# A four-layer image block on eight cores: the first layer's collections of head sums move from SyncE's queue to GpSimd's, with GpSimd's table work cut into six parts between them

## The chip, the cores and the metric

One Trainium2 chip, all eight cores, each with one image of the batch and without exchange between them. The metric is the device time of the slowest core in microseconds.

## The reference

The input x has the shape 8 x 32 x 32 x 192. Four layers follow one another, each on a group-normed x (32 groups of 6 channels) and added to x:

```
x = x + L0(gn(x))   # A: attention, 12 heads of 16, rotary embedding, all 1024 tokens
x = x + L1(gn(x))   # B: selective scan in four directions, with convolution and gate
x = x + L2(gn(x))   # C: attention with decomposed relative position bias
x = x + L3(gn(x))   # D: neighbourhood attention, window 7 x 7
```

In the attention of L0:

```
attn = softmax(einsum('bhqd,bhkd->bhqk', q * SCALE, k))
out = einsum('bhqk,bhkd->bhqd', attn, v)
return einsum('bhwc,cd->bhwd', out, proj_w) + proj_b
```

## The kernel before, in words

Channels lie on 96 partitions in two halves, tokens (1024) in the free dimension. The engines run four layers A, B, C, D one after the other, each engine with its own program, and semaphores between them.

**An attention layer.** A head is cut into 8 steps (STEPS; 4 in D) of 128 tokens. TensorE computes the scores of step n (L788), VectorE their row maxima (mx, L1126), and 13 steps later (LEAD) TensorE computes the transposed scores again with the maxima taken off (L818); ScalarE exponentiates them (pt, L991) and TensorE sums the values (L848) for all of a head into PSUM (px). The 17th row of each head's sums is the softmax denominator. ScalarE copies the finished sums of head h to os[h % 2] (`outputs`, L1001). Heads 0 to 11 follow one another without a break.

**Collection.** os holds the head's sums in four quarters of partitions; `collect(nc, eng, m, L, h)` brings them to their places by five DMAs: one for the denominators (dn, L1222) and four for the sums (oc, L1226). Before the change, in layer A, SyncE issues it, at the step where `left == 2` in `attn_sync`, and with one semaphore for even and one for odd heads (o_in). In layers C and D GpSimd issues it (`attn_pool`), with one semaphore for all heads (o_in_pool), and so with a wait ahead of each collection for the landing of the one before (L1219). Who waits for a collection: ScalarE, before it writes os for head h (for that of head h - 2); VectorE's `reciprocal(c)` (L1145), for the last two of the six heads of half c. From the reciprocal follow TensorE's spread (L725), the products with oc (L1153), the projection (L732) and the residual sums (L1165). The half of heads 0 to 5 gets its reciprocal and products some 8 steps after its last head; that of heads 6 to 11 at the end of the layer.

**SyncE in layer A.** `attn_sync` walks through the steps in order. At each second step from the tenth it issues one of the later loads (`late_loads`, needed by GpSimd's set-up and by the layers C and D, and `scan_loads`); at `left == 0` it waits for TensorE and loads q and k of the head four further on (L1278, L1279); at n = 8h + 9 it waits for nm and sends head h's maxima into the rows of qs (L1286, from head 2 on); at `left == 2` it collects.

**GpSimd in layer A.** It clears rows of qs and ks, then `set_up` waits for all 23 late loads (L1737) and makes: hot, spread and far from their float32 inputs (L1738 to L1742), the scaling of weights of layer C (L1744, L1745), and two tables of relative positions, relh and relw, as three bf16 terms in bands of rows. For each table a loop runs twice over a copy to bf16 (L1751), a product with lorows (L1753) and a subtraction in the form of a sum (L1755), each behind a drain, and a last copy closes it (L1757). After the last drain it raises the semaphore set_up.

**The seam between A and B.** `scan_vector` takes the layer's statistics (L420), moments (L427 to L431), variance (L436 to L440) and the norm (L446), and then waits for set_up, ahead of the copy to wdt (L1570); the wait is also what keeps the tiles of the scan, which lie where the inputs of the tables lay, from being written before GpSimd is done. Small operations up to L1581 follow, and then L1586 waits for ScalarE's pad (L1474), which comes from TensorE's L1355 on the normed xn. TensorE waits for set_up too, ahead of its projection of u, about 19 us later. GpSimd's next work after set_up is in the scan (L1707).

Of the kernel before, what the change touches and what calls it, by code (L numbers as in the profile page):

```python
# [13 lines left out]
ALU = mybir.AluOpType  # L14
# [4 lines left out]
H, W, C = 32, 32, 192  # L19
N = H * W  # L20
NH, HD = 12, 16
# [12 lines left out]
ATTN = ("A", "C", "D")  # L34
# [44 lines left out]
OUT_IN = {"A": 16 * (1 + QT), "C": 16 * (1 + QT), "D": 16 * 2 * NHF}  # L79
# [55 lines left out]
class NormSignals:  # L135


    def __init__(self, sem):
        self.stats = sem("stats")
        self.stat_sums = sem("stat_sums")  # L140
        self.sums_used = sem("sums_used")
        self.var = sem("var")
        self.rstd = sem("rstd")
        self.xn = sem("xn")


class HeadSignals:


    def __init__(self, sem):  # L150
        self.stored = [sem(f"stored{i}") for i in range(2)]
        self.heads = [sem(f"heads{i}") for i in range(NBUF)]
        self.nm_in = [sem(f"nm_in{i}") for i in range(2)]
        self.o_in = [sem(f"o_in{i}") for i in range(2)]
        self.o_in_pool = sem("o_in_pool")


# [326 lines left out]
def total_steps(L):  # L484

    return NH * STEPS[L]
# [37 lines left out]
def steps_in(plan):  # L524

    return range(min(plan), max(plan) + 1)
# [18 lines left out]
def stored_before(L):  # L545

    return STORE_OUT * NC * ATTN.index(L)
# [6 lines left out]

def collected_before(L):

    return sum(OUT_IN[K] for K in ATTN[1:ATTN.index(L)]) * NH


def collected(m, L, h):  # L560

    if L == "A":
        return m.h.o_in[h % 2], OUT_IN[L] * (h // 2 + 1)
    return m.h.o_in_pool, collected_before(L) + OUT_IN[L] * (h + 1)


# [6 lines left out]
def maxima_ready(L, n):  # L573

    return n % STEPS[L] == 1 and STEPS[L] <= n <= total_steps(L) + 1
# [637 lines left out]
def collect(nc, eng, m, L, h):  # L1213

    s = m.s[L]
    c, i = divmod(h, HC)
    landed, _ = collected(m, L, h)
    if L != "A" and (L, h) != ("C", 0):
        eng.wait_ge(landed, collected_before(L) + OUT_IN[L] * h)  # L1219
    eng.wait_ge(s.os, h + 1)  # L1220
    if L != "D":
        eng.dma_start(m.dn[c][NT * i:NT * (i + 1), :],  # L1222
                     m.os[h % 2][HD::32, :].rearrange("q (t n) -> q t n", n=P)).then_inc(landed, 16)
        for q in range(QT):
            o = m.os[h % 2][32 * q:32 * q + HD, :]
            eng.dma_start(m.oc[HD * i:HD * (i + 1), c, q * QF:(q + 1) * QF], o).then_inc(landed, 16)  # L1226
        return
    for f in range(NHF):
        total_row = m.sum[h % 2][32 * f + HD:32 * f + HD + 1, :].rearrange("r (t n) -> r t n", t=NT // 2)
        rows = slice(NT * i + NT // 2 * f, NT * i + NT // 2 * (f + 1))  # L1230
        eng.dma_start(m.dn[c][rows, :], total_row).then_inc(landed, 16)  # L1231
    for f in range(NHF):
        o = m.sum[h % 2][32 * f:32 * f + HD, :]
        eng.dma_start(m.oc[HD * i:HD * (i + 1), c, f * HF:(f + 1) * HF], o).then_inc(landed, 16)
# [8 lines left out]
def attn_sync(nc, sp, m, L, later=()):  # L1243
    s = m.s[L]
    steps, total, lead = STEPS[L], total_steps(L), LEAD[L]
    plan = agenda(L)

    def store(i):

        which, c = JOBS[i]  # L1250
        rows = slice(c * CP, (c + 1) * CP)
        for p, r in COPIES[which]:
            sp.wait_ge((s.hi, s.lo)[p], i + 1)
            part = (m.hi, m.lo)[p][i % 2][:].bitcast(F32)
            sp.dma_start(m.qkd[which, r, rows, :], part).then_inc(m.h.stored[i % 2], 16)

    def part_store(c):

        rows = slice(c * CP, (c + 1) * CP)
        sp.wait_ge(s.part_lo, c + 1)  # L1260
        r = 0
        for n in THREE:
            sp.dma_start(m.qbd[r:r + n, rows, :].rearrange("p r n -> r p n"),
                         m.part[c][:, 0:n, :]).then_inc(s.parts_out, 16)
            r += n

    def load(h):


        u, row = h % NBUF, h * HD  # L1270
        rows = slice(row, row + HD)
        for i in range(2):
            sp.wait_ge(m.h.stored[i], stored_before(L) + STORE_OUT * (h // HC + 1))
        if L == "C":
            sp.wait_ge(s.parts_out, PARTS_OUT * (h // HC + 1))
            sp.dma_start(m.qb[u][:], m.qbd[:, rows, :]).then_inc(m.h.heads[u], 16)
        q, k = m.qs[u].bitcast(F32), m.ks[u].bitcast(F32)
        sp.dma_start(q[ROW_Q:ROW_M, :], m.qkd[0, :, rows, :]).then_inc(m.h.heads[u], 16)  # L1278
        sp.dma_start(k[ROW_Q:ROW_M, :], m.qkd[1, :, rows, :]).then_inc(m.h.heads[u], 16)  # L1279

    def maxima(h):

        sp.wait_ge(s.nm, h + 1)
        for r in range(MR):
            dst, src = m.qs[h % NBUF][ROW_M + r:ROW_M + r + 1, :].bitcast(F32), m.nm[h % 2][:, r, :].bitcast(F32)
            sp.dma_start(dst.rearrange("r (t n) -> r t n", t=NT), src).then_inc(m.h.nm_in[h % 2], 16)  # L1286

    for n in steps_in(plan):
        for kind, i in plan.get(n, []):
            if kind == "store":  # L1290
                store(i)
            if kind == "part_store":
                part_store(i)
            if (kind, i) == (("part_store", 0) if L == "C" else ("store", 1)):
                for h in range(NBUF):
                    load(h)
        if n >= LATER_AT and n % 2 == 0 and (n - LATER_AT) // 2 < len(later):
            dst, src, arrived = later[(n - LATER_AT) // 2]
            sp.dma_start(dst, src).then_inc(arrived, 16)
        h, left = divmod(n - lead, steps)  # L1300
        if left == 0 and 1 <= h and h - 1 + NBUF < NH:
            sp.wait_ge(s.st_ps, 2 * steps * h)
            load(h - 1 + NBUF)
        if maxima_ready(L, n) and n // steps - 1 >= EARLY_MAXIMA:
            maxima(n // steps - 1)
        if L == "A" and left == 2 and 1 <= h <= NH:
            collect(nc, sp, m, L, h - 1)

# [386 lines left out]
def scan_pool(nc, pool, m):  # L1697

    s = m.s["B"]
    for i in range(TILES - 1):  # L1700
        k, j = divmod(i, NG)
        if j == 0:
            pool.wait_ge(s.crep, NHF * (k + 1))
        pool.wait_ge(s.h, i + 1)
        if i >= HCS:
            pool.wait_ge(s.y, NHF * ((i - HCS) // BANDS + 1))
        nc.gpsimd.tensor_tensor(m.hc[i % HCS][:], m.hs[i % HSS][:], m.crep[k % 2][:], ALU.mult).then_inc(s.hc, 1)  # L1707
        if k + 1 < KD and j == 3:
            pool.wait_ge(s.ln, k + 2)
            nc.gpsimd.tensor_tensor(m.t0[:], m.t0[:], m.t1[:], ALU.subtract)  # L1710
        if k + 1 < KD and j == 4:
            nc.gpsimd.drain()
            nc.gpsimd.tensor_tensor(m.du[:], m.du[:], m.t0[:], ALU.subtract).then_inc(s.tail, 1)
# [21 lines left out]
def set_up(nc, pool, m):  # L1735

    pool.wait_ge(m.late_in, LATE_IN)  # L1737
    nc.gpsimd.tensor_copy(m.hot[0:POS, :], m.hot_in[:]).then_inc(m.hot_set, 1)  # L1738
    nc.gpsimd.memset(m.hot[POS:WIDE, :].bitcast(F32), 0.0)
    nc.gpsimd.drain()  # L1740
    nc.gpsimd.tensor_copy(m.spread[:], m.spread_in[:])
    nc.gpsimd.tensor_copy(m.far[:], m.far_in[:])  # L1742

    nc.gpsimd.tensor_scalar(m.w["C"].qkb[:, 2:4], m.w["C"].qkb[:, 2:4], HD ** -0.5, None, ALU.mult)  # L1744
    nc.gpsimd.tensor_scalar(m.w["C"].qkv[:, :, C:2 * C], m.w["C"].qkv[:, :, C:2 * C], HD ** -0.5, None, ALU.mult)  # L1745
    nc.gpsimd.drain()

    for i, rel in enumerate((m.relh, m.relw)):
        v = m.rel_in[i][:]
        for step in range(2):  # L1750
            nc.gpsimd.tensor_copy(rel[:], v)  # L1751
            nc.gpsimd.drain()
            nc.gpsimd.tensor_scalar(m.rel_t, rel[:], m.lorows[:, step:step + 1], None, ALU.mult)  # L1753
            nc.gpsimd.drain()
            nc.gpsimd.tensor_tensor(v, v, m.rel_t, ALU.add)  # L1755
            nc.gpsimd.drain()
        nc.gpsimd.tensor_copy(rel[:], v)  # L1757
    nc.gpsimd.drain().then_inc(m.set_up, 1)


# [29 lines left out]
def build(nc, d, out):  # L1790
    ctx = ExitStack()
    nc.disable_value_cache = True
    with ctx:
        m = allocate(nc, ctx)
# [63 lines left out]
        @block.gpsimd  # L1858
        def _(pool):

            for rows in (*m.qs, *m.ks):
                nc.gpsimd.memset(rows[0:POS, :].bitcast(F32), 0.0).then_inc(m.pos_zero, 1)
            set_up(nc, pool, m)
            scan_pool(nc, pool, m)
            rest_pool(nc, pool, m)
            attn_pool(nc, pool, m, "C")
            attn_pool(nc, pool, m, "D")
# [57 lines left out]
```

## Time and profile before

| | us |
|---|---|
| median of 3 runs | 977.98 |
| lowest and highest of them | 976.76 and 990.91 |
| the profiled execution | 981.83 |
| its span on the slowest core (2) | 980.0 |
| spans of the eight cores | 971.6 to 980.0 |
| mean granted TensorE clock of the cores | 0.888 to 0.895 |

The rows below come from core 2 of the profiled execution. Times are us from the first instruction; the execution's own time is 1.83 us longer than the span. PE is TensorE, DVE VectorE, ACT ScalarE, POOL GpSimd, SPq the instructions by which SyncE issues DMAs. A row of a timeline has its start, its length, engine, line and operation, what is written and read, and in brackets how long the engine had been idle and which event ended that. Layer A lasts to about 246 us, B to about 528, C to about 826.

### The profile page before, as it was taken

Reading aid. Unit: us, or ns where it says so; the run is one execution under the profiler, and the core shown is the slowest. Engines: PE = TensorE matmul, PEld = TensorE weight load, DVE = VectorE, ACT = ScalarE, POOL = GpSimd, SP = SyncE. Lnnn points to the kernel's source line nnn. Section 1 sums busy time; section 2 is a strip of 40 time slices with the busy share of each in tenths; the row PEclk is TensorE's granted clock in tenths of the full one; section 3 lists DMA queues with packets and bytes.
Section 4 is the critical chain, followed back from the end, with each engine's and each line's share of the span. In section 5 each row is a group of like instructions: output and inputs, shape, how many; then the busy total and the mean of one; then the engine's idle time right before and its main releaser. Section 6 shows DMA issues by size and latency. Waiting matters only on the chain.

```text
span 980.0 us, 12074 instructions; the slowest of 8 cores (971.6 to 980.0 us)
## 1 busy us (share of the span) xinstructions
PE 834.2 (85%) x4686; PEld 430.0 (44%) x4686; DVE 608.9 (62%) x579; ACT 422.6 (43%) x718; POOL 226.6 (23%) x197
## 2 busy tenths in 40 slices
PE   6779999999956576784788589999999999778898
PEld 2445555544323222222213356666666643433443
DVE  3776777732748898899965386666666604344542
ACT  1316776762235343343212315555546550235551
POOL 3000009300006476584621000111211111002231
PEclk8959999999985788796899759999999999969989
DMA  4361222000015455454541450101100002431201
GB/s 101 118 190 33 71 76 67 24 7 7 0 51 125 124 124 140 120 123 125 131 74 40 161 187 25 32 29 47 38 29 29 5 8 45 146 128 59 63 25 38
DMA packets 29160, 72.60 MB, mean 74 GB/s; under 512 B 7632, under 2 KB 10744, under 8 KB 29104
## 3 DMA queue, kind: packets, MB, share of 16 engines
q1 hardware_dynamic: 25008, 68.53, 25.3%
q0 software_dynamic: 3456, 1.68, 0.8%
q10 hardware_dynamic: 640, 1.62, 0.5%
q8 instruction: 37, 0.61, 0.3%
q14 instruction: 19, 0.16, 0.1%
HBM read 48.00 MB, written 18.87 MB: 68 GB/s over the span
## 4 chain that ended last, share of the span: by engine, by line
PE 32%; DMA 9%; DVE 5%; ACT 2%; issue 1%; POOL 1%; SPq 1%; ACTq 0%; DVEq 0%; POOLq 0%
PE ring L818 7%; PE ring L788 5%; PE px L848 5%; PE ring L823 4%; DMA oc<-os 3%; PE ring L765 3%; DMA ks<-qk_split 3%; PE px L857 2%; PE ring L732 1%; DVE mx L1126 1%; PE px L1394 1%; DMA dts<-dt_rows 1%; PE ring L675 1%; PE ring L725 1%; POOL dn L1231 1%
## 5 line engine op out<-in xcount | busy, mean ns | idle before, releaser
L1126 DVE TENSOR_REDUCE mx<-ring 128x1 f32<-128x1024 f32 (+1 forms) x240 | 265.5, 1139 | 134.9 <-PE ring L788 134.5
L991 ACT ACTIVATE pt<-ring 128x512 f32<-128x512 f32 (+1 forms) x480 | 249.8, 571 | 153.4 <-PE ring L818 86.2
L818 PE MATMUL ring<-qs,ks 114*128 114x512 f32 (+1 forms) x480 | 186.1, 433 | 13.1 <-DMA qs<-nm 7.0
L788 PE MATMUL ring<-ks,qs 112*128 112x512 f32 (+1 forms) x480 | 153.7, 436 | 24.5 <-issue 12.5
L1707 POOL TENSOR_TENSOR hc<-hs,crep 128x1024 f32<-128x1024 f32 x47 | 114.5, 2440 | 195.1 <-DVE hs L1655 188.8
L1380 PE MATMUL ring<-duh,spread 96*128 96x512 f32 x192 | 79.2, 548 | 74.0 <-DVE hs L1655 68.0
L788 PEld LDWEIGHTS ring<-ks,qs 112*128 112x128 f32 x480 | 93.9, 212 | 79.5 <-issue 37.3
L1655 DVE TENSOR_TENSOR_SCAN hs<-dts,ring 128x1024 f32<-128x1024 f32 x48 | 109.7, 2286 | 28.9 <-ACT dts L1536 26.7
L818 PEld LDWEIGHTS ring<-qs,ks 114*128 114x128 f32 x480 | 87.8, 194 | 88.5 <-ACT pt L991 61.9
L848 PE MATMUL px<-pt,vo 128*32 128x256 f32 x1536 | 103.6, 387 | 0.0
L1380 PEld LDWEIGHTS ring<-duh,spread 96*128 96x128 f32 x192 | 43.2, 244 | 133.7 <-DVE hs L1655 102.2
L1536 ACT ACTIVATE dts<-dts,arow 128x1024 f32<-128x1024 f32 x48 | 54.4, 1146 | 93.5 <-DMA dts<-dt_rows 93.5
L823 PE MATMUL ring<-rl,hot 96*128 96x512 f32 x192 | 77.0, 401 | 0.0
L1222 POOL DMA_DIRECT2D dn<-os x12 | 7.3, 609 | 256.2 <-ACT os L1001 256.2
L1394 PE MATMUL px<-hc,fold 128*32 128x512 f32 x192 | 61.8, 962 | 0.0
L1641 DVE TENSOR_TENSOR ring<-ring,brep 128x1024 f32<-128x1024 f32 x48 | 58.0, 1209 | 4.8 <-PE ring L1380 4.8
L848 PEld LDWEIGHTS px<-pt,vo 128*32 128x32 f32 x1536 | 40.4, 110 | 45.5 <-issue 28.6
L1111 DVE TENSOR_TENSOR rl<-ring,qs 32x1024 fp32r<-32x1024 f32 x24 | 29.1, 1213 | 34.7 <-ACT qs L965 34.6
L1145 DVE RECIPROCAL rdn<-dn 48x128 f32<-48x128 f32 x6 | 5.7, 943 | 60.9 <-DMA oc<-os 60.9
L857 PE MATMUL px<-pt,vo 128*32 128x384 f32 (+1 forms) x240 | 43.3, 462 | 0.0
L1231 POOL DMA_DIRECT2D dn<-os x24 | 12.1, 507 | 127.8 <-DVE os L1139 105.2
L965 ACT ACTIVATE qs<-ring 32x1024 fp32r<-32x1024 f32 x24 | 24.3, 1014 | 39.3 <-PE ring L765 39.3
(179 smaller groups left out, 779.0 us busy)
## 6 DMA issues: line engine op xcount, KB each, us to landing
dts<-dt_rows SPq DMA_DIRECT2D x48, 512.0 KB
qk_split<-hi SPq DMA_DIRECT2D x24, 384.0 KB, 4.8
qs<-qk_split SPq DMA_DIRECT2D x36, 192.0 KB
ks<-qk_split SPq DMA_DIRECT2D x36, 192.0 KB
qk_split<-lo SPq DMA_DIRECT2D x12, 384.0 KB, 9.7
qb<-q_parts SPq DMA_DIRECT2D x12, 192.0 KB
dt_rows<-xn ACTq DMA_DIRECT2D x4, 384.0 KB, 3.0
q_parts<-part SPq DMA_DIRECT2D x2, 576.0 KB, 5.7
```

Of the source, the lines that this page charges most:

```text
L788: last = nc.tensor.matmul(out[:, f * HF:f * HF + nk], qs[0:ROW_M, t * P:(t + 1) * P], ks[0:ROW_M, k0:k0 + nk], start=True, stop=True)
L818: last = nc.tensor.matmul(m.wps[:, f, 0:nq], ks[0:ROWS, t * P:(t + 1) * P], qs[0:ROWS, q0:q0 + nq], start=True, stop=L != "C")
L823: last = nc.tensor.matmul(m.wps[:, f, 0:nq], m.hot[:, t * P:(t + 1) * P], m.rl[h % NBUF][:, q0:q0 + nq], start=False, stop=True)
L848: last = nc.tensor.matmul(m.px[32 * q:32 * q + 32, h % 2, 0:QF], v, pt[:, q * QF:(q + 1) * QF], start=t == 0, stop=t == NT - 1, skip_group ...
L857: last = nc.tensor.matmul(m.px[32 * g:32 * g + 32, h % 2, lo - f * HF:hi - f * HF], m.vo[:, t, VW * h:VW * h + VC], pt[:, lo - q0:hi - q0] ...
L991: nc.scalar.activation(m.pt[g % PTB][:, f * nq:(f + 1) * nq], m.wps[:, f, 0:nq], ACT.Exp, scale=1.0 if L == "C" else HD ** -0.5).then_inc( ...
L1126: nc.vector.tensor_reduce(out, ps, AX.X, ALU.max).then_inc(s.mx_used, 1)
L1380: last = nc.tensor.matmul(m.s2[:, i % 2, f * HF:(f + 1) * HF], m.spread[:, ORDER[j], :], m.duh[k % 2][:, part, f * HF:(f + 1) * HF], start ...
L1394: return nc.tensor.matmul(m.px[32 * band:32 * (band + 1), f, :], m.fold[:, v, :], rhs, start=False, stop=t >= TILES - BANDS, skip_group_ch ...
L1641: nc.vector.tensor_tensor(m.s2[:, i % 2, :], m.s2[:, i % 2, :], m.brep[k % 2][:], ALU.mult).then_inc(s.bt, 1)
L1655: nc.vector.tensor_tensor_scan(m.hs[i % HSS][:], m.dts[i % DTS][:], m.s2[:, i % 2, :], 0.0, ALU.mult, ALU.add).then_inc(s.h, 1)
L1707: nc.gpsimd.tensor_tensor(m.hc[i % HCS][:], m.hs[i % HSS][:], m.crep[k % 2][:], ALU.mult).then_inc(s.hc, 1)
```

## The change

All collections of layer A are issued by GpSimd, with o_in_pool as in C and D; the semaphores o_in go, and C's first collection gets the wait for the one before too. GpSimd's program for layer A is a new function `first_pool`: it goes through the twelve heads, collects each, and does a part of the old `set_up` behind heads 6 (the copies), 7 (the scales) and 8 to 11 (one turn of a table's loop each, with the closing copy behind the second turn). The semaphore set_up is raised after head 11's part. The instructions of the table work are the same as before; each turn now starts with a drain. SyncE keeps all else in its order.

```diff
@@ class HeadSignals
-        self.o_in = [sem(f"o_in{i}") for i in range(2)]
         self.o_in_pool = sem("o_in_pool")
@@
 def collected_before(L):
 
-    return sum(OUT_IN[K] for K in ATTN[1:ATTN.index(L)]) * NH
+    return sum(OUT_IN[K] for K in ATTN[:ATTN.index(L)]) * NH
 
 def collected(m, L, h):
 
-    if L == "A":
-        return m.h.o_in[h % 2], OUT_IN[L] * (h // 2 + 1)
     return m.h.o_in_pool, collected_before(L) + OUT_IN[L] * (h + 1)
@@ def collect
-    if L != "A" and (L, h) != ("C", 0):
+    if (L, h) != ("A", 0):
         eng.wait_ge(landed, collected_before(L) + OUT_IN[L] * h)
@@ def attn_sync
-        if L == "A" and left == 2 and 1 <= h <= NH:
-            collect(nc, sp, m, L, h - 1)
@@ def set_up
     nc.gpsimd.tensor_copy(m.spread[:], m.spread_in[:])
     nc.gpsimd.tensor_copy(m.far[:], m.far_in[:])
 
+
+def set_up_scales(nc, m):
+
     nc.gpsimd.tensor_scalar(m.w["C"].qkb[:, 2:4], m.w["C"].qkb[:, 2:4], HD ** -0.5, None, ALU.mult)
     nc.gpsimd.tensor_scalar(m.w["C"].qkv[:, :, C:2 * C], m.w["C"].qkv[:, :, C:2 * C], HD ** -0.5, None, ALU.mult)
+
+
+def set_up_table(nc, m, i, step):
+
+    rel, v = (m.relh, m.relw)[i], m.rel_in[i][:]
     nc.gpsimd.drain()
-
-    for i, rel in enumerate((m.relh, m.relw)):
-        v = m.rel_in[i][:]
-        for step in range(2):
-            nc.gpsimd.tensor_copy(rel[:], v)
-            nc.gpsimd.drain()
-            nc.gpsimd.tensor_scalar(m.rel_t, rel[:], m.lorows[:, step:step + 1], None, ALU.mult)
-            nc.gpsimd.drain()
-            nc.gpsimd.tensor_tensor(v, v, m.rel_t, ALU.add)
-            nc.gpsimd.drain()
+    nc.gpsimd.tensor_copy(rel[:], v)
+    nc.gpsimd.drain()
+    nc.gpsimd.tensor_scalar(m.rel_t, rel[:], m.lorows[:, step:step + 1], None, ALU.mult)
+    nc.gpsimd.drain()
+    nc.gpsimd.tensor_tensor(v, v, m.rel_t, ALU.add)
+    nc.gpsimd.drain()
+    if step == 1:
         nc.gpsimd.tensor_copy(rel[:], v)
+
+
+def first_pool(nc, pool, m):
+
+    for h in range(NH):
+        collect(nc, pool, m, "A", h)
+        if h == 6:
+            set_up(nc, pool, m)
+        if h == 7:
+            set_up_scales(nc, m)
+        if h >= 8:
+            set_up_table(nc, m, (h - 8) // 2, h % 2)
     nc.gpsimd.drain().then_inc(m.set_up, 1)
@@ gpsimd's program
-            set_up(nc, pool, m)
+            first_pool(nc, pool, m)
             scan_pool(nc, pool, m)
```

## Rows read from the trace of the kernel before

**Rows 1.** The page's head and TensorE's row: busy us, share, instructions.

```profile
span 980.0 us, 12074 instructions; the slowest of 8 cores (971.6 to 980.0 us)
...
PE 834.2 (85%) x4686; PEld 430.0 (44%) x4686; DVE 608.9 (62%) x579; ACT 422.6 (43%) x718; POOL 226.6 (23%) x197
```

**Rows 2.** SyncE's own waits, 88 to 236 us: total, times, longest.

```profile
SPq L1222 <- ACT os L1001: 47.4, 12, 9.2
SPq L1286 <- DVE nm L1131: 15.1, 10, 4.1
SPq L1278 <- PE ring L818: 6.6, 7, 1.0
```

**Rows 3.** Timeline of SyncE's issues: collections of heads 5, 6, 9, 10, 11.

```profile
151.96 0.62 SPq L1222 DMA_DIRECT2D dn<-os  x1
152.62 2.47 SPq L1226 DMA_DIRECT2D oc<-os  x4
...
164.77 0.61 SPq L1222 DMA_DIRECT2D dn<-os  x1
...
206.00 0.58 SPq L1222 DMA_DIRECT2D dn<-os  x1
...
218.78 0.59 SPq L1222 DMA_DIRECT2D dn<-os  x1
...
231.94 0.59 SPq L1222 DMA_DIRECT2D dn<-os  x1
232.58 2.41 SPq L1226 DMA_DIRECT2D oc<-os  x4
```

**Rows 4.** Timeline of the seam between A and B, ScalarE and VectorE.

```profile
231.53 0.38 ACT L1001 ACTIVATE os<-px 128x256 f32<-128x256 f32 x1 [3.55 <-PE px L848]
...
236.28 0.94 DVE L1145 RECIPROCAL rdn<-dn 48x128 f32<-48x128 f32 x1 [26.13 <-DMA oc<-os]
...
240.39 1.61 DVE L1165 SCALAR_TENSOR_TENSOR x<-ring,proj_bA,x 96x512 f32<-96x512 f32 x2 [0.34 <-PE ring L732]
241.92 0.68 DVE L420 BATCH_NORM_STATS2 gn<-x 96x6 f32<-96x512 f32 x1
...
246.22 0.16 DVE L429 TENSOR_TENSOR gt<-mv 96x2 f32<-96x2 f32 x1
...
249.76 0.55 DVE L1570 COPY wdt<-px 96x384 f32<-96x384 f32 x1
...
254.66 0.81 DVE L1586 TENSOR_SCALAR t<-pad,convw,convb 96x1024 f32<-96x1024 f32 x1 [3.64 <-ACT pad L1474]
```

**Rows 5.** Timeline of GpSimd's set-up: its start and the second table.

```profile
144.99 1.03 POOL L1738 CAST hot<-hot_in 64x1024 fp32r<-64x1024 f32 x1 [137.07 <-DMA proj_wD<-in_proj_wD]
...
165.60 1.04 POOL L1751 CAST relw<-rel_in 96x1024 bf16<-96x1024 f32 x1
...
172.31 1.03 POOL L1751 CAST relw<-rel_in 96x1024 bf16<-96x1024 f32 x1
...
179.02 1.04 POOL L1757 CAST relw<-rel_in 96x1024 bf16<-96x1024 f32 x1
```

**Rows 6.** Timeline of the end of layer C, where GpSimd collects the last head.

```profile
811.74 0.38 ACT L1001 ACTIVATE os<-px 128x256 f32<-128x256 f32 x1 [3.78 <-PE px L848]
812.70 0.59 POOL L1222 DMA_DIRECT2D dn<-os  x1 [12.27 <-ACT os L1001]
813.28 1.92 POOL L1226 DMA_DIRECT2D oc<-os  x4
816.40 0.94 DVE L1145 RECIPROCAL rdn<-dn 48x128 f32<-48x128 f32 x1 [28.88 <-DMA oc<-os]
```

**Rows 7.** Scan: line L1613 (ns min/median/max), and one of it beside GpSimd.

```profile
L1613 DVE SCALAR_TENSOR_TENSOR xn<-t,xn x4: 1222/3429/3472, 278.7 to 438.2; 96x1024 f32<-96x1024 f32 x4
...
329.99 2.36 POOL L1707 TENSOR_TENSOR hc<-hs,crep 128x1024 f32<-128x1024 f32 x1 [1.81 <-DVE hs L1655]
330.01 3.42 DVE L1613 SCALAR_TENSOR_TENSOR xn<-t,xn 96x1024 f32<-96x1024 f32 x1
```

## The prediction, made before the change was run

> **What bounds the kernel now.** I read the head of the page first, then the DMA queue's own waits in the first layer, then the timelines of SyncE and GpSimd there, and last the seam between the first layer and the scan. The page gives a span of 980.0 us on the slowest core, the others down to 971.6 us, with TensorE busy in 85% of it [rows 1]. The execution took 981.83 us, 1.83 us more than its span, and lies 3.85 us above the median of the three timed runs (977.98 us).
>
> What the reader is to see for this change is the state of the queue that is relieved. In the first layer SyncE waits for work in each of the three kinds of issue that it has: 12 times of 12 for ScalarE's os ahead of a collection, 10 times for VectorE's nm ahead of the maxima, 7 times for TensorE ahead of a head's load [rows 2]. A queue that always waits for its producers is never the late one: nothing of this stage starts later because a collection stood ahead of it. The pace of the stage is the same with GpSimd at work and without. From the collection of 151.96 to that of 164.77 is 12.81 us, with GpSimd in its table work all through; from 206.00 to 218.78 is 12.78 us, with GpSimd idle [rows 3]. So in the stretch in which collections and table work are dealt out anew neither of them holds the end.
>
> The place where they could is the seam. VectorE's reciprocal of the second half of the heads waits for the last collection (26.13 us idle, released by a DMA oc<-os), and every later step of the layer hangs on it [rows 4]. Some 13 us further on VectorE waits for set_up, ahead of L1570. Before the change that wait is met at once, as GpSimd is done at 180.06 us (179.02 + 1.04) [rows 5].
>
> **The change part by part.**
>
> SyncE loses 12 collections of five issues: 0.58 to 0.62 us for the dn one and 2.41 to 2.47 us for four oc ones in the rows shown [rows 3]. That is about 3.05 us of issuing for each head, behind a wait of 3.95 us (47.4 / 12) [rows 2]. Loads of later weights that stood behind a collection start sooner, by at most the 7.0 us of both. Their takers are GpSimd's set-up and the scan. The set-up found them landed at 144.99 us [rows 5] and now starts behind the seventh collection, at about 164.77 + 3.08 = 168 us; the scan starts far later. I take 0 for this, as all three kinds of issue end on their producers [rows 2].
>
> The last collection moves from SyncE to GpSimd. SyncE starts 0.03 us after os ends (231.53 + 0.38 = 231.91, start at 231.94) and has issued all five at 234.99 (232.58 + 2.41); the reciprocal starts at 236.28, 4.37 us after os ended [rows 3, 4]. How GpSimd does the same work is seen at the end of the third layer: os ends at 812.12 (811.74 + 0.38), the first issue starts 0.58 us later, the fifth is out at 815.20 (813.28 + 1.92), and the reciprocal starts at 816.40, 4.28 us after os ended [rows 6]. It starts later and issues faster, which evens out: 4.28 - 4.37 = -0.09 us. A bound from above: a late start and SyncE's own pace together, 0.58 + 3.05 + 1.29 (236.28 - 234.99) = 4.92, or +0.55 us; from below: SyncE's start with GpSimd's pace, 0.03 + 2.50 + 1.20 = 3.73, or -0.64 us. I take the row of the same work, -0.09.
>
> The Trainium skill, DMA: Bandwidth & Descriptors, section Specifications, gives about 1 us to the first byte for a DMA issued by GpSimd and 0.6 us for one of SyncE or ScalarE. By that page the seam would grow by 0.4 us, where the two rows of this kernel make it shrink by 0.09; the rows decide, and by either it is far below what can be measured.
>
> The collections ahead of the last are needed two heads later by ScalarE, and by the first reciprocal (heads 4 and 5, whose order with respect to GpSimd's work is free, since set_up now stands behind head 6). One head lasts 12.8 us; the longest stretch of GpSimd work between two collections, collection and wait included, is 3.08 + 7.75 = 10.8 us. So each collection finds GpSimd free about 2 us before its os, and its result lands more than 20 us ahead of ScalarE's wait. The added wait for the collection before, ahead of each, is for DMAs issued a head ago. Behind it on GpSimd there are only the five issues and a piece. All this costs 0. If the 2 us of cover were gone, a collection would be late by the excess, still under ScalarE's 20.
>
> The table work itself: a piece without the closing copy takes 6.71 us (165.60 to 172.31), one with it 7.75 us (172.31 to 180.06) [rows 5]. Five of the six parts (the copies of set_up behind head 6, the scales behind head 7, three table pieces behind heads 8 to 10) stand between collections. The first layer's heads ran at the same pace beside the same instructions [rows 3]; cost 0, and nothing is given back where they stood before.
>
> The last piece is the one that moves onto the seam. GpSimd has issued the last collection 3.08 us after os ended, by the third layer's rows [rows 6]; in the first layer that is 231.91 + 3.08 = 234.99. The piece adds a drain (under 0.2) and 7.75, then another drain: set_up rises at about 243.1 us. VectorE comes to its wait at 249.76 [rows 4], 6.7 us later. And that wait has cover of its own: the small operations behind it end at 251.02 (254.66 - 3.64), and VectorE then sits idle 3.64 us for ScalarE's pad [rows 4]. So the end moves only from a piece that is 6.7 + 3.6 = 10.3 us late. Cost 0.
>
> What the last piece does to VectorE beside it needs a second look. In the scan L1613, which reads two SBUF tensors, takes 1.22 us at least and 3.43 us in the median of 4; one that started at 330.01 beside a GpSimd operation of 329.99 took 3.42 us [rows 7]. So operations of that kind do wait for GpSimd here, 2.2 us each. From 235 to 243 us VectorE has the reciprocal, two oc products, the four residual sums and statistics; each reads one large SBUF tensor, the other operand comes from PSUM (L1165: x<-ring,proj_bA,x) [rows 4]. The first that reads two is L429 at 246.22, 3.1 us after the piece's end [rows 4]. The oc products beside the earlier table work are part of the head pace. I take 0; the bound below is 0 as well, the bound above is GpSimd's whole work in that stretch, 7.75 us, if every operation had to take turns with it.
>
> The Trainium skill speaks against the change just there: GPSIMD Engine Reference, section 8. Key points, says that GpSimd shares its SBUF interfaces with VectorE and that instructions with two SBUF inputs, or in a 2-port mode, meet contention. L1613 agrees with it. By that rule the seam costs nothing as long as the piece ends before L429, since none of the operations beside it has two SBUF tensors.
>
> Two semaphores go and one wait of the third layer is added, on a count long reached: 0.
>
> The sum: 981.83 - 0.09 = 981.74 us for the profiled execution, or 977.98 - 0.09 = 977.9 us against the median.
>
> **The rivals.**
>
> *The last piece holds the seam (slower).* One mechanism: GpSimd's last piece runs beside the residual sums and statistics, they take turns at the shared interface, and the seam stretches. For it: 2.2 us on L1613 [rows 7]. Against it: the operands above, and the head pace of 12.81 beside table work. It decides from the first operation that has to wait; one of them gives +2.2, all of GpSimd's work +7.75. A late piece through other causes costs nothing up to 10.3 us and one for one after. Time: 977.9 + 2.2 to 977.9 + 7.8, so 980 to 986 us. It doesn't reach 2%, which is 19.6 us here; for that the piece would have to end near 273 us, 30 us late, and nothing in these rows is that long.
>
> *SyncE's queue was holding something (faster).* With its collections gone, maxima and loads would go out sooner. For it: it issues 3.05 us of collection in each head. Against it: every maxima issue waited for nm in [rows 2], so the collection had ended by then. If nonetheless each of the ten later heads gained as much as GpSimd's dearer start is apart from SyncE's, 0.58 us, it would be 5.8 us: 972 us.
>
> *The clock, or the core that is slowest, falls out otherwise.* The eight cores run the same program and differ by 8.4 us (971.6 to 980.0) [rows 1]. A shift at the seam changes what is drawn there. It gives about half of that to either side: 974 to 982 us.
>
> *It doesn't do what it says.* The piece's first drain could wait for the landing of the collection's DMAs. Landing is seen at the reciprocal, 1.2 us after the last issue (816.40 - 815.20) [rows 6]; each part would be later by 1.2 us, within the 2 us between heads and the 6.7 us at the seam: 977.9 us. It is no case of its own in time and shares the forecast's chance.
>
> **How the numbers follow.** The forecast, the waiting drains included, gets 0.72, the draw of the slowest core beyond 2 us 0.13, the seam held 0.11, the queue relieved 0.04. The predicted time is the likeliest case's, 977.9 us. The low end takes in most of the draw of cores below (974) and part of the gain of the queue: 972. The high end takes in the draw above and the seam held at the full length of the piece: 986. A measurement of this kernel tells about 2% from no change, 958 to 997 us. No case reaches either end; for what I have not thought of I leave 0.01 faster and 0.02 slower, and 0.97 within.
>
> **What would show it.** Right: GpSimd's collections start 0.5 to 0.6 us after each os; heads still 12.8 us apart; the reciprocal at the seam 4.2 to 4.5 us after os ends; the last relw copy ends 8 us after the last issue, at about 243 us; L1570 follows norm's apply with no idle time; the residual sums at 0.80 us each (1.61 for two) as before [rows 4]. Wrong: idle time ahead of L1570 with GpSimd as releaser; L1165 or L420 (0.68 us [rows 4]) much longer; an os or rdn later against its head; or SyncE's loads and maxima earlier against their heads together with a pace under 12.7 us. A changed stretch after 284 us with an unchanged seam would speak for the clock, not for the change.

## The result, and the profile after

The changed kernel takes 983.7 us in the median of 20 runs (979.52 to 1037.02), the kernel before 978.33 us in as many beside it (974.86 to 990.91). The ratio is 1.004, 95% interval 1.0022 to 1.0058: slower by 0.4%, inside what 2% calls the same, and inside the stated range of 972 to 986, but not the 977.9 us of the forecast. Some executions find the cores of a die at a lower clock and take longer, as the one of 1037.02 us and the profiled one of e9 below; ratios and mean spans leave them out. The cores of these twenty runs of the kernel before are not on record one by one, but those of a later batch (beside e1 to e4) are: averaged over eight cores and all runs of a kernel, a core's span is 972.5 us (±0.3, standard errors here and below) before and 975.8 us (±0.4) after, and the granted TensorE clock 0.8912 and 0.8890. The change run in that later batch, e2, gives 975.9 us (±0.3). The profiled execution took 985.52 us.

The head of the page after and its list of DMA queues (packets, bytes in MB, share):

```profile
span 983.7 us, 12089 instructions; the slowest of 8 cores (972.3 to 983.7 us)
...
q1 hardware_dynamic: 23328, 67.69, 24.6%
q0 software_dynamic: 5376, 2.52, 1.0%
q10 hardware_dynamic: 640, 1.62, 0.5%
```

The kernel before has here:

```profile
q1 hardware_dynamic: 25008, 68.53, 25.3%
q0 software_dynamic: 3456, 1.68, 0.8%
q10 hardware_dynamic: 640, 1.62, 0.5%
```

The queue q1, SyncE's, has 1680 packets fewer: 60 DMAs, 28 packets each on average. ScalarE's DMAs go through another queue, q10: its 12 maxima issues of 4 KB and four issues of 384 KB make up the 1.62 MB. It carries the same 640 packets before and after. q0 is GpSimd's.

The waits of SyncE after, from 80 to 240 us, which answer to [rows 2]; the wait for os is gone with the collections, the others stay (in the same stretch before, the one for TensorE had 29.3 us in 8 times):

```profile
SPq L1283 <- DVE nm L1128: 76.1, 10, 10.7
SPq L1275 <- PE ring L815: 27.9, 8, 22.2
```

The seam after, on core 7, answers to [rows 4] (three line numbers less; start, length, engine, line, operation, idle time before it and who ended that):

```profile
230.01 0.38 ACT L998 ACTIVATE os<-px 128x256 f32<-128x256 f32 x1 [3.55 <-PE px L845]
...
230.99 0.63 POOL L1219 DMA_DIRECT2D dn<-os  x1 [2.59 <-ACT os L998]
...
231.62 1.92 POOL L1223 DMA_DIRECT2D oc<-os  x4
...
234.78 0.94 DVE L1142 RECIPROCAL rdn<-dn 48x128 f32<-48x128 f32 x1 [26.15 <-DMA oc<-os]
235.03 1.03 POOL L1750 CAST relw<-rel_in 96x1024 bf16<-96x1024 f32 x1 [1.49 <-issue]
...
238.90 1.60 DVE L1162 SCALAR_TENSOR_TENSOR x<-ring,proj_bA,x 96x512 f32<-96x512 f32 x2 [0.34 <-PE ring L729]
...
241.70 1.03 POOL L1757 CAST relw<-rel_in 96x1024 bf16<-96x1024 f32 x1
...
246.81 1.53 DVE L445 TENSOR_SCALAR xn<-x,gs,gr 96x1024 f32<-96x1024 f32 x2 [0.64 <-ACT gr L453]
...
248.26 0.55 DVE L1565 COPY wdt<-px 96x384 f32<-96x384 f32 x1
```

The reader is to see that nothing moved here. os ends at 230.39, the reciprocal starts 4.39 us later (4.37 before), the residual sums take 1.60 us for two (1.61 before), and the first operation behind the wait for set_up, L1565, has no idle time ahead of it. The first layer as a whole has not changed either: from the first os to the twelfth are 143.98 us before and 143.97 after, mean of the eight cores. The loss is not in the layer that was edited. It comes in later ones.

Where, the start of the third and of the fourth layer tells. SyncE's issues at the start of the third layer (length is the time that the issue holds the engine), before:

```profile
557.09 2.57 SPq L1276 DMA_DIRECT2D qb<-q_parts  x1
559.71 2.30 SPq L1278 DMA_DIRECT2D qs<-qk_split  x1
562.05 1.23 SPq L1279 DMA_DIRECT2D ks<-qk_split  x1
```

and after:

```profile
554.53 0.75 SPq L1273 DMA_DIRECT2D qb<-q_parts  x1
555.32 4.78 SPq L1275 DMA_DIRECT2D qs<-qk_split  x1
560.47 0.90 SPq L1276 DMA_DIRECT2D ks<-qk_split  x1
```

The same three DMAs, issued in the same order: 2.57, 2.30, 1.23 has become 0.75, 4.78, 0.90. The length of the qs issue differs little among the eight cores or the runs of a kernel: 2.30 to 2.34 us in every profile whose SyncE issues as many DMAs as before, 4.57 to 4.97 us in those of e2 and e4, and 4.67 to 4.78 us in the one of the change. At the start of the fourth layer, the stores of the split operands, ScalarE's two maxima issues and the first scores of TensorE that need them, before:

```profile
856.13 1.22 SPq L1255 DMA_DIRECT2D qk_split<-lo  x1
857.39 2.32 SPq L1255 DMA_DIRECT2D qk_split<-hi  x2
859.75 1.06 SPq L1255 DMA_DIRECT2D qk_split<-lo  x1
...
861.38 1.49 ACTq L982 DMA_DIRECT2D qs<-nm  x2
...
867.06 1.01 PE L818 MATMUL ring<-qs,ks 114*128 114x384 f32 x2 [2.45 <-DMA qs<-nm]
```

and after:

```profile
855.13 0.42 SPq L1252 DMA_DIRECT2D qk_split<-lo  x1
855.60 2.74 SPq L1252 DMA_DIRECT2D qk_split<-hi  x2
858.38 1.53 SPq L1252 DMA_DIRECT2D qk_split<-lo  x1
...
859.74 2.36 ACTq L979 DMA_DIRECT2D qs<-nm  x2
...
866.33 1.01 PE L815 MATMUL ring<-qs,ks 114*128 114x384 f32 x2 [3.35 <-DMA qs<-nm]
```

ScalarE needs 2.36 us for the two issues instead of 1.49, and TensorE waits 3.35 us instead of 2.45: 0.9 us on these two cores. Over 24 cores with either pattern (before, e1 and e3 against the change, e2 and e4) the time between VectorE's ninth maximum of this layer and its tenth grows by 0.73 us (±0.08); the tenth waits for scores that TensorE computes behind the ones shown. The third layer's start costs nothing that shows: the three issues with the gaps between them take 6.8 us instead of 6.2, but VectorE is as far behind at 700 us as at 545 (0.6 us).

Why ScalarE's issue grows is open. Its own queue has taken the same DMAs in both kernels; what differs is SyncE's burst just ahead of it.

The rest of the 3.3 us that a core loses on average comes in smaller parts, which I took from VectorE's operations in order, averaged over the cores of the same three profiles of each side (whose ends lie 2.3 us apart). Up to the input of the scan the two are level (-0.15 us); in the scan, at 385 and 460 us, the changed one is 0.8 and 1.1 us behind, at the start of the fourth layer 0.7, at 882 us 1.5 and at 933 us 2.5. The scan's part cannot be told from the scatter between profiles of one kernel. The fourth layer's has a row of its own, the granted clock from 870 to 960 us, mean of eight cores: 0.954, 0.966, 0.974, 0.961 and 0.954 in the five profiles with the pattern of before (before, e1, e3, e5, e6), 0.936, 0.953, 0.954, 0.939, 0.954 and 0.943 in the six with that of after (the change, e2, e4, e10, e11, e7). That is 0.962 against 0.946, so 1.6% of some 83 us of TensorE, an estimated 1.3 us; the two groups touch at 0.954, and VectorE's operations show 0.9 us between 882 us and the end. The window of core 0, before and after (the clock is the third number from the right):

```profile
870.00:960.00 90.00, 83.46 (x442) 36.94 (x442) 42.00 (x63) 49.38 (x114) 22.89 (x47) 0.98 0.15 46
```

```profile
870.00:960.00 90.00, 83.23 (x434) 37.24 (x431) 41.95 (x62) 49.06 (x113) 21.93 (x44) 0.93 0.16 47
```

### The profile page after: what moved, and what is told of

Read it like the earlier page. It is cut to its first block, busy times and chain, and to the rows that moved or that the text cites. A ratio compares the mean times of both kernels' runs of the same rounds, so it can differ in the third digit from the quotient of the medians.

```text
span 983.7 us, 12089 instructions; the slowest of 8 cores (972.3 to 983.7 us)
## 1 busy us (share of the span) xinstructions
PE 842.6 (86%) x4686; PEld 434.4 (44%) x4686; DVE 608.8 (62%) x579; ACT 423.1 (43%) x718; POOL 256.5 (26%) x257
## 3 DMA queue, kind: packets, MB, share of 16 engines
q1 hardware_dynamic: 23328, 67.69, 24.6%
q10 hardware_dynamic: 640, 1.62, 0.5%
## 4 chain that ended last, share of the span: by engine, by line
PE 34%; DMA 9%; DVE 5%; ACT 2%; issue 1%; SPq 1%; POOL 1%; ACTq 0%; DVEq 0%; POOLq 0%
PE ring L815 7%; PE ring L785 6%; DMA ks<-qk_split 5%; PE px L845 5%; PE ring L820 4%; PE ring L762 3%; PE px L854 3%; DMA dts<-dt_rows 2%; DVE mx L1123 1%; PE px L1389 1%; PE ring L729 1%; PE ring L672 1%; DMA oc<-os 1%; DVE hs L1650 1%; PE ring L722 1%
## 5 line engine op out<-in xcount | busy, mean ns | idle before, releaser
L1375 PE MATMUL ring<-duh,spread 96*128 96x512 f32 x192 | 81.9, 565 | 67.2 <-DVE hs L1650 61.1
L1219 POOL DMA_DIRECT2D dn<-os x24 | 14.7, 610 | 418.3 <-ACT os L998 418.3
L1389 PE MATMUL px<-hc,fold 128*32 128x512 f32 x192 | 63.8, 1012 | 0.0
L1228 POOL DMA_DIRECT2D dn<-os x24 | 12.0, 506 | 134.9 <-DVE os L1136 129.2
L1223 POOL DMA_DIRECT2D oc<-os x96 | 45.9, 485 | 0.2 <-issue 0.2
```

The source lines that it names most:

```text
L1375: last = nc.tensor.matmul(m.s2[:, i % 2, f * HF:(f + 1) * HF], m.spread[:, ORDER[j], :], m.duh[k % 2][:, part, f * HF:(f + 1) * HF], start ...
L1389: return nc.tensor.matmul(m.px[32 * band:32 * (band + 1), f, :], m.fold[:, v, :], rhs, start=False, stop=t >= TILES - BANDS, skip_group_ch ...
```

## The experiments

Four explanations stood after the result. *Queue*: what matters is that SyncE's queue has taken 60 DMAs fewer, because the lengths of issues in later bursts depend on how many it has taken before. *Placement*: the table work beside VectorE, or the last piece at the seam, costs the time. The third was that GpSimd's own DMAs cost, the fourth a draw of the cores. The runs together, so that the text under each can be short (the ratio is to the kernel before, run beside it on the same chip; span is the mean over cores and runs, against 971.9 to 972.5 us for before; third layer is the length in us of the qs issue that took 2.30 above, fourth layer that of the second of ScalarE's two, wait VectorE's, as told above, from the start of the one maximum to the start of the next, 0.82 us of it the maximum's own; each the mean of the eight cores; DMAs is the number that SyncE's queue takes, against before):

| run | DMAs | ratio, 95% interval | span | third layer | fourth layer | wait |
|---|---|---|---|---|---|---|
| before | 0 | | 972.5 | 2.30 | 0.85 | 4.15 |
| e1 before again | 0 | 0.9997, 0.9977 to 1.0016 | 972.8 | 2.30 | 0.78 | 4.05 |
| e2 change again | -60 | 1.0036, 1.0012 to 1.0061 | 975.9 | 4.68 | 1.52 | 4.73 |
| e3 parts alone | 0 | 0.9994, 0.9974 to 1.0013 | 971.3 | 2.30 | 0.77 | 4.01 |
| e4 collections alone | -60 | 1.0023, 1.0004 to 1.0042 | 975.0 | 4.77 | 1.58 | 4.95 |
| e5 SyncE issues kept | 0 | 1.0005, 0.9982 to 1.0028 | 973.9 | 2.30 | 0.78 | 4.12 |
| e6 GpSimd issues added | 0 | 1.0009, 0.9986 to 1.0031 | 973.6 | 2.30 | 0.74 | 3.95 |
| e7 SyncE issues twice | +60 | 1.0088, 1.0058 to 1.0119 | 980.3 | 4.60 | 1.53 | 4.70 |
| e8 issues kept, half | -30 | 1.0013, 0.9990 to 1.0036 | 973.0 | 2.31 | 1.05 | 4.32 |
| e9 issues kept, tiny | 0 | 1.0008, 0.9989 to 1.0027 | 973.5 | 2.30 | 0.75 | |
| e10 one head earlier | -60 | 1.0036, 1.0008 to 1.0065 | 975.0 | 4.67 | 1.48 | 5.08 |
| e11 late last part | -60 | 1.0060, 1.0032 to 1.0088 | 978.9 | 4.66 | 1.49 | 4.94 |
| e12 issues kept, nine | -15 | 1.0023, 1.0002 to 1.0044 | 974.6 | 2.45 | 1.02 | 4.20 |

**e1 and e2, both kernels again, unchanged.**

> The kernel before, unchanged, compared with itself. If a median of this kernel can be off by 0.4% through the draw of the cores' clocks alone, this ratio may lie 0.3 to 0.5% from 1 (3 to 5 us) in either direction. If the 0.4% of the change is an effect of its own, this run gives 1.000 within about 0.15%, 977 to 980 us.

> The changed kernel, unchanged, on the same chip as the run before it. Theory 1 (the change costs by itself, in the scan and after it, where the profiled cores showed a lower TensorE clock): ratio 1.003 to 1.006, 981 to 984 us. Theory 2 (chance): as likely below as above the kernel before, ratio 0.997 to 1.003.

The kernel before repeats at 0.9997, the change at 1.0036. Both measurements of the change leave 1 outside their intervals; a draw it is not.

**e3, the parts without the collections.** SyncE collects as before, GpSimd's table work is dealt out behind os as in the change:

```diff
+def first_pool(nc, pool, m):
+    for h in range(6, NH):
+        pool.wait_ge(m.s["A"].os, h + 1)
+        if h == 6:
+            set_up(nc, pool, m)
...
+            set_up_table(nc, m, (h - 8) // 2, h % 2)
```

> SyncE collects as before; only GpSimd's table work is cut into six parts, each behind the os of heads 6 to 11. If the place of the table work (its last part at the seam) carries the 0.4%, ratio 1.003 to 1.006. If the collections by GpSimd carry it, or chance, 1.000 within 0.002. The seam: reciprocal 4.37 us after os ends as in the kernel before, the last part done about 8 us after os, some 9 us ahead of the wait.

0.9994, and a mean span 1.2 us (±0.6) under before: the placement of the table work, the seam's piece included, costs nothing.

**e4, the collections without the tables' steps.** The change, where the steps of set_up_table except its closing copy go; the tables' second and third bf16 terms are left out.

```diff
-    nc.gpsimd.drain()
-    nc.gpsimd.tensor_copy(rel[:], v)
...
-    nc.gpsimd.tensor_tensor(v, v, m.rel_t, ALU.add)
-    nc.gpsimd.drain()
     if step == 1:
         nc.gpsimd.tensor_copy(rel[:], v)
```

> GpSimd collects; of each table's work only the closing copy is left (the tables' second and third terms are left out), so GpSimd has 2 us of table work in place of 28. If the collections by GpSimd carry the 0.4%, ratio 1.003 to 1.006; if the table work's place does, 1.000 within 0.002, and set_up rises some 7 us earlier at the seam without effect.

1.0023, and the long issues of the change. The loss goes with the collections, though the interval alone would not part it from the half of it.

**e5, SyncE's number of issues kept.** The change, and SyncE issues five DMAs of the same shapes for each head, at the old place, from a constant to a tile that is not in use yet. VectorE waits for the last of them before it writes that tile at the seam; that costs nothing, as its operations at 270 us are as far from those of before as at 100 us:

```diff
+def idle_copies(nc, eng, m, h):
...
+    eng.wait_ge(m.s["A"].os, h + 1)
...
+    for q in range(QT):
+        eng.dma_start(m.xn[0:HD, 0, q * QF:(q + 1) * QF], src[8 * q:8 * q + HD, 0:QF]).then_inc(m.idle, 16)
...
+        if L == "A" and left == 2 and 1 <= h <= NH:
+            idle_copies(nc, sp, m, h - 1)
```

> The changed kernel, with SyncE issuing at each collection's old place five copies of the same shapes (from the constant sel into xn, which is idle then; they add work and compute nothing). SyncE's DMA queue has then seen as many DMAs as in the kernel before. Theory A (what is lost comes from how far SyncE's queue has advanced: its later transfers in the scan and at the starts of layers C and D meet the queue at another place): ratio 1.000 within 0.002, the issue of qs<-nm at the start of D back from 1.5 to 0.8 us per DMA, the scan's dts loads as early as in the kernel before. Theory B (GpSimd's own DMAs cost): ratio 1.003 to 1.005 and the 1.5 us stay.

More work than in the change, and less time: 1.0005, a mean span of 973.9 us against 975.8 and 975.9. It is still 1.5 us (±0.6) above before. The issues at the start of the third layer have their old lengths again:

```profile
553.66 2.61 SPq L1287 DMA_DIRECT2D qb<-q_parts  x1
556.31 2.30 SPq L1289 DMA_DIRECT2D qs<-qk_split  x1
558.66 1.22 SPq L1290 DMA_DIRECT2D ks<-qk_split  x1
```

and so has ScalarE at the start of the fourth:

```profile
857.93 1.46 ACTq L980 DMA_DIRECT2D qs<-nm  x2
...
863.94 1.01 PE L816 MATMUL ring<-qs,ks 114*128 114x384 f32 x2 [2.78 <-DMA qs<-nm]
```

**e6, GpSimd's issues added, SyncE's kept.** e3, with the idle copies issued by GpSimd ahead of its part of each head:

```diff
+    for h in range(NH):
+        idle_copies(nc, pool, m, h)
```

> SyncE collects as in the kernel before; the table work is in six parts as in the changed kernel, and GpSimd issues for each head five idle copies of the shapes of a collection. Theory A: 1.000 within 0.002, and 0.8 us for qs<-nm at the start of D. Theory B: 1.003 to 1.005 and 1.5 us.

1.0009, with the issues of before (2.56 and 2.30 us at the third layer's start). GpSimd's 60 DMAs by themselves do not bring the pattern. They may bring some time: this run differs from e3 only in them and in VectorE's wait for them, and against before its mean span is +1.2 us where e3's is -1.2, a difference of 2.4 (±0.9) between runs of two batches.

**e7, SyncE's issues twice.** The kernel before, with idle copies by SyncE behind each collection (`idle_copies(nc, sp, m, h - 1)` behind `collect`).

> The kernel before, with SyncE issuing five idle copies more behind each collection: the queue is as much further on as it is behind in the changed kernel. Theory A: the issue lengths at the starts of C and D and the scan's landings change again, ratio anywhere from 0.996 to 1.005; Theory B: all as in the kernel before, 1.000.

1.0088, slower than the change, and by two things. The pattern of issues is that of the change (4.60 and 1.53 us), though the count is off to the other side. And here SyncE does become late in the first layer. Its waits from 80 to 240 us, and its issues between two heads:

```profile
SPq L1223 <- ACT os L1002: 35.1, 12, 5.8
SPq L1292 <- PE ring L819: 26.1, 8, 22.0
```

```profile
104.15 0.73 SPq L1245 DMA_DIRECT2D xn<-sel  x1
...
104.92 2.45 SPq L1248 DMA_DIRECT2D xn<-sel  x4
105.13 0.27 DVE L1132 SCALAR_TENSOR_TENSOR nm<-px,nm 8x128 fp32r<-8x128 f32 x1
...
108.04 1.40 SPq L1300 DMA_DIRECT2D qs<-nm  x2
```

The wait for nm, which stood at 10 times in [rows 2], is gone: nm is ready at 105.40, and the maxima go out at 108.04. In this stretch os comes at 100.03, 113.84 and 128.06, so 14 us apart instead of 12.8. From the first os to the twelfth that is 5.5 us in the mean of the cores. So the queue had room for the collections and not for twice their number.

**e8 and e12, the count between.** e5, with idle copies for heads 0 to 5 alone (`1 <= h <= NH // 2`), and for heads 0 to 8.

> The changed kernel, with SyncE issuing the five idle copies for heads 0 to 5 only: the queue stands half way. Theory A: a third pattern of issue lengths, ratio against the kernel before anywhere from 0.996 to 1.005 and not tied to the changed kernel's. Theory B: 1.003 to 1.005.

> The changed kernel with SyncE's idle copies for heads 0 to 8: three quarters of the way. Theory A: a fourth pattern of issue lengths at the starts of C and D; ratio 0.997 to 1.004, by what pattern it is. If it is under 1.000 by more than 0.001, a place of the queue better than that of the kernel before exists.

ScalarE's issue has lengths of its own, 1.05 and 1.02 us, between those of before and of the change, and the wait is 4.32 and 4.20; SyncE's issue in the third layer is as before in e8 (2.31) and near it in e12 (2.45). The ratios are 1.0013 and 1.0023; the order of the two is not resolved, and none of the counts tried beats the kernel before. e12 speaks against the wait as the whole of the loss: it is 0.05 us above before, and yet the ratio leaves 1 outside its interval and the mean span is 2.7 us (±0.7) above before.

**e9, the same count with next to no bytes.** e5, each copy 8 bytes a row:

```diff
-        eng.dma_start(m.xn[0:HD, 0, q * QF:(q + 1) * QF], src[8 * q:8 * q + HD, 0:QF]).then_inc(m.idle, 16)
+        eng.dma_start(m.xn[0:HD, 0, q * QF:q * QF + 2], src[8 * q:8 * q + HD, 0:2]).then_inc(m.idle, 16)
```

> As the run that kept SyncE's issues, but each of the idle copies moves pieces of 8 bytes instead of 512 and 1024 bytes, in as many pieces. If it is the count of what the queue has taken that sets the later pattern: issue lengths at the starts of C and D as in the kernel before (qs<-nm 0.8 us), ratio 1.000 within 0.002. If the bytes or the time of the copies count: the changed kernel's pattern (1.5 us) and 1.003 to 1.005.

1.0008, and the pattern of before (2.30 and 0.75). So the bytes are not what counts. The copies have as many packets as in e5 (25008 on q1 in both, and before), so whether it is the number of DMAs or of packets no run tells apart. Beside the same runs of before, e9's mean span is 1.5 us (±0.7) under that of e10, where the 60 are missing, and 1.7 us (±0.5) above before.

**e10, the change with its parts one head earlier.** The scales stand behind head 6, the table pieces behind heads 7 to 10; nothing is left behind the last collection.

```diff
-        if h == 7:
             set_up_scales(nc, m)
-        if h >= 8:
-            set_up_table(nc, m, (h - 8) // 2, h % 2)
+        if 7 <= h <= 10:
+            set_up_table(nc, m, (h - 7) // 2, (h - 7) % 2)
```

> The changed kernel with the table pieces behind heads 7 to 10 and the scales behind head 6, so that nothing is left on the seam. Theory A (SyncE's queue): as the changed kernel, 1.003 to 1.005, qs<-nm at the start of D 1.5 us. If the last piece on the seam cost anything, this is faster than the changed kernel.

1.0036, as in e2. The last piece at the seam is not what costs.

**e11, the last piece made late on purpose.** The closing copy of the second table, with a drain, eleven times.

```diff
-        nc.gpsimd.tensor_copy(rel[:], v)
+        for _ in range(11 if i == 1 else 1):
+            nc.gpsimd.tensor_copy(rel[:], v)
+            nc.gpsimd.drain()
```

> The changed kernel with the closing copy of the last table done ten times more, about 12 us. set_up then rises near 255 us where VectorE comes to its wait at 248: it waits some 6.8 us, 3.6 of which were idle time before, so the end moves by about 3.2 us against the changed kernel, ratio against the kernel before 1.006 to 1.008. If the cover were not there: 6.8 us or more.

GpSimd and VectorE at the seam:

```profile
241.35 13.27 POOL L1758 CAST relw<-rel_in 96x1024 bf16<-96x1024 f32 x11
...
242.57 1.02 DVE L1557 TENSOR_SCALAR arow<-arow 128x48 f32<-128x48 f32 x1
...
245.21 0.69 DVE L428 TENSOR_TENSOR gt<-mv 96x2 f32<-96x2 f32 x1
...
247.94 2.27 DVE L445 TENSOR_SCALAR xn<-x,gs,gr 96x1024 f32<-96x1024 f32 x2 [0.64 <-ACT gr L453]
...
254.77 0.56 DVE L1565 COPY wdt<-px 96x384 f32<-96x384 f32 x1 [4.55 <-POOLq L1772]
```

Now the wait is real, 4.55 us, released by GpSimd. The idle time of 3.65 us that VectorE has later, ahead of its first convolution step, is used up. Small operations ahead of it are longer too: L1557 takes 1.02 us and L428 0.69, where they take 0.17 and 0.16 in the change. Counted from GpSimd's dn issue, the first convolution step, L1581, starts 25.4 us on, 22.2 in the change. The ratio rises to 1.0060, the mean span by 3.1 us against the change, of which the clock may hold a part: it is 0.74 from 240 to 380 us in this profile, 0.78 in those of the change.

## Why the prediction was wrong, point by point

- *SyncE loses 12 collections of five issues; "I take 0 for this, as all three kinds of issue end on their producers".* This is the step that failed. Its reasoning holds for the stretch that it looked at: the first layer lasts 143.97 us after 143.98. But the DMAs taken out also change what the queue does later, and I read only the first layer's rows. Sixty fewer give SyncE another sequence of issue lengths at the bursts of later layers, and with it goes a longer issue of ScalarE's at the start of the fourth, which lies on the path. With the count as before, in e5, e6 and e9, the lengths are those of before and the ratios 1.0005, 1.0009 and 1.0008; with it off by 60, in e2, e4, e10 and the change itself, 1.0036, 1.0023, 1.0036 and 1.0040. The intervals of single runs overlap; the sizes agree in all seven. The mean spans say how much of the loss goes with the count: 1.5 us above before with it kept (e5, e6, e9), 3.0 us without (e2, e4, e10), so 1.5 us (±0.5), half of it; by the ratios of the slowest core it is 2.4 us. Of that, +0.73 us is seen as the wait at the start of the fourth layer. The step should have carried a term of 1.5 to 2.4 us; the other half of the loss is not explained by it.
- *The last collection: -0.09 us.* Right: 4.39 us from the end of os to the reciprocal, 4.37 before. By the first-byte figures of the Trainium skill, DMA: Bandwidth & Descriptors, section Specifications, an estimate had 0.4 us more for GpSimd's DMA; the trace does not show it.
- *The collections ahead: 0.* Right in the first layer; the pace of the heads is the same. Their issue takes 0.60 to 0.64 and 1.91 to 1.92 us, as in [rows 6]. Whether GpSimd's 60 DMAs cost something later is open (e6 against e3).
- *The table pieces: 0.* Right (e3). But a drain behind GpSimd's own DMA issues was put at under 0.2 us and takes about 1.5: the row L1750 has 1.49 us ahead of it, against 0.18 ahead of L1752, where the drain stands behind a computing instruction. That is about the rival of drains that wait for the landing, which was put at 1.2 us: the reciprocal, released by the same DMAs, starts 0.25 us ahead of L1750. Whether it is the landing that the drain waits for was not tried.
- *The last piece, and 6.7 us of slack.* Right in kind, mis-sized by the drain. It ends at 242.73 us, 12.3 us after os instead of 11.2, and VectorE's wait is met 5.5 us before it comes to L1565 (248.26). e11 showed the second cover as well, the 3.65 us of idle time behind it.
- *VectorE beside GpSimd: 0.* Right for the change (L1162 at 0.80 us each). e11 shows what it would be with VectorE's normalization under GpSimd's copies: L445 takes 2.27 us for two instead of 1.53. L445 reads one SBUF tensor. The Trainium skill, GPSIMD Engine Reference, section 8. Key points, names instructions with two SBUF inputs or in a 2-port mode; L445 could only be of the second sort. That it grows beside GpSimd agrees with the rule; in which mode it ran no row shows. L428, which has two SBUF inputs and grows from 0.16 to 0.69 us, agrees with it as well.
- *The range and the rivals.* 983.7 us lies within the stated range by luck: above 982 us it is covered only by the seam held, whose mechanism did not happen. The seam held: refuted by e3 and e10. The queue relieved: no gain; the queue was no bound. The draw of cores, to which the prediction gave 974 to 982 us: e1 repeats at 0.9997, the change at 1.0036 after 1.0040 and its two variants at 1.0023 and 1.0036, so the difference is not a draw, though a part of it shows in the clock.

What stays open: how a number of DMAs or packets taken becomes a sequence of issue lengths, and how SyncE's sequence comes to lengthen an issue of ScalarE's, whose own queue is unchanged; no run looked inside a queue. That the lower clock in the fourth layer follows from the longer wait at its start was not tried either: the two go together in the profiles, no more. And half of the loss is unexplained: in e5, e6 and e9 the mean span is still 1.2 to 1.7 us (±0.5 to ±0.7) above before. GpSimd's 60 DMAs are in all three, e3 is without them and not above before; that they carry this half fits these numbers and is not shown, as e3 and the three ran in different batches.

## What to carry to other kernels

Moving DMAs from one queue to another may cost time even where the queue that is relieved always waits for its producers: compare the issue lengths of the next bursts, of the other queues too, not only of the stage that was edited. An edit that loses a few tenths of a per cent with its own stage unchanged is tested by putting back issues of no use, so that the count is as before, and by each half of the move alone; what the test returns is compared with what was lost, as it may be only a part. And for a piece of work put onto a seam, find both the wait and the idle time behind it; making the piece late on purpose shows both in one run.

## What the runs showed of the hardware

- The length of a DMA issue of SyncE goes with how much its queue has taken before, in DMAs or packets, and not with the bytes of that: the same issue takes 2.30 to 2.34 us on every core of before, e1, e3, e5, e6 and e9 (25008 packets on q1 in the run), and 4.5 to 5.0 us with 60 DMAs fewer (23328 packets) or 60 more (26688).
- An issue of ScalarE's changes with it, though its queue takes 640 packets in every run: 0.63 to 0.97 us on the cores of the first group, 0.78 to 1.79 of the second, 0.8 and 1.5 in the mean.
- A drain on GpSimd behind five of its own DMA issues takes about 1.5 us (1.44 to 1.76 over the cores of the change), while behind a computing instruction the idle time is 0.2 us.
- GpSimd stood still for 3.02 us ahead of L1736 with nothing that the profile shows it to wait for. It does so at this instruction, for 3.02 to 4.83 us, on all cores of the ten kernels in which GpSimd issues DMAs in the first layer, and passes it after 0.13 to 0.14 us in before, e1, e3 and e7; why was not tried:

```profile
167.42 0.94 POOL L1734 MEMSET hot<- 32x1024 f32 x1
171.38 1.47 POOL L1736 CAST spread<-spread_in 96x1536 fp32r<-96x1536 f32 x1 [3.02 <-issue]
```
